# Linear attention in a macaron block: probability products of the first queries contract the first keys only, as 64x64 tiles

### What does this kernel compute?

```python
Q = _phi((x @ Wq).reshape(b, t, H, DH)).transpose(0, 2, 1, 3)
K = _phi((x @ Wk).reshape(b, t, H, DH)).transpose(0, 2, 1, 3)
V = (x @ Wv).reshape(b, t, H, DV).transpose(0, 2, 1, 3)
KV = jnp.einsum('bhti,bhtj->bhtij', K, V)
S = jnp.cumsum(KV, axis=2)
z = jnp.cumsum(K, axis=2)
num = jnp.einsum('bhti,bhtij->bhtj', Q, S)
den = jnp.maximum(jnp.einsum('bhti,bhti->bht', Q, z), EPS_DEN)[..., None]
out = (num / den).transpose(0, 2, 1, 3).reshape(b, t, H * DV)
return out @ Wo
```

### What was edited?

Inside a chunk of 128 keys and 128 queries, the first 64 queries see only the first 64 keys. Before, both halves of the queries contract all 128 keys, with zeros where the mask is. Now the second half still contracts 128 keys, in eight matmuls of a pair, and the first half contracts 64 keys, in eight matmuls of 64x64 tiles. For that the position of the first keys alternates by chunk (`early_key`), which a permuted identity (`swap`) does while the rows are turned, and the mask changes its order with it. The eight small matmuls are issued as two groups of four, each over all four quarters of the array. The part of the earlier chunks and the first group now stand ahead of the scores, the second group and the eight large ones behind them. In the scores of the first pair, the second keys now meet 64 queries in place of 128.

```diff
-                for c in (0, 2, 1, 3):
-                    for h in ((0, 1), (1, 0))[c // NH]:
-                        t = queries_after(b, p, c, h)
-                        s, to = slice(c * P + h * HEAD, c * P + (h + 1) * HEAD), slice(h * HEAD, (h + 1) * HEAD)
+                for c in range(NC):
+                    early = early_key(c)
+                    for h in (early, 1 - early):
+                        s, to = slice(c * P + h * HEAD, c * P + (h + 1) * HEAD), half(h)
+                        t = slice(c * P, (c + 1) * P) if h == early else s
...
-            def attend(b, p):
+            def first_keys(b, p, swapped, done=None):
+
+                pe.wait_ge(masked, b * (2 * NP) + 2 * p + 2)
+                for c in (0, 2, 1, 3):
+                    e, kr, qr = early_key(c) ^ swapped, half(early_key(c)), half(early_row(c))
+                    last = pe.matmul(av_rows[qr, e, c, 0:HEAD + 1], probs[kr, p % 2, e, c, kr],
+                                     v_aug[kr, c, p, e, 0:HEAD + 1], start=False, stop=(done is av_filled),
+                                     skip_group_check=True)
+                if done is not None:
+                    last.then_inc(done, 1)
+
+            def all_keys(b, p, done=None):
 
                 for e in range(2):
-                    pe.wait_ge(masked, b * (2 * NP) + 2 * p + e + 1)
-                    for c in range(NC):
-                        for h in range(2):
-                            r = slice(h * HEAD, (h + 1) * HEAD)
-                            last = pe.matmul(av_rows[r, e, c, 0:HEAD + 1], probs[:, p % 2, e, c, r],
-                                             v_aug[:, c, p, e, 0:HEAD + 1],
-                                             start=False, stop=(c == NC - 1), skip_group_check=True)
-                last.then_inc(av_filled, 1)
+                    for c in (0, 2, 1, 3):
+                        kr, qr = half(1 - early_key(c)), half(1 - early_row(c))
+                        last = pe.matmul(av_rows[qr, e, c, 0:HEAD + 1], probs[:, p % 2, e, c, kr],
+                                         v_aug[:, c, p, e, 0:HEAD + 1],
+                                         start=False, stop=(done is not None and c == NC - 1), skip_group_check=True)
+                if done is not None:
+                    last.then_inc(done, 1)
+
+            def attend_last(b, p):
+
+                earlier_chunks(b, p)
+                first_keys(b, p, 0, half_filled)
+                all_keys(b, p)
+                pe.wait_ge(half_filled, b * NP + p + 1)
+                first_keys(b, p, 1, av_filled)
...
+                    if p > 0:
+                        earlier_chunks(b, p - 1)
+                        first_keys(b, p - 1, 0, half_filled)
                     scores(b, p)
                     if late_turn:
                         turn_out(b, p - 2)
                     if p > 0:
-                        earlier_chunks(b, p - 1)
-
-                        attend(b, p - 1)
+
+                        pe.wait_ge(half_filled, b * NP + p)
+                        first_keys(b, p - 1, 1)
+                        all_keys(b, p - 1, av_filled)
                     if p + 1 < NP:
                         keys_values(b, p + 1)
...
-                                      causal[:].unsqueeze(2).to_broadcast([P, 2, NC // 2, P]),
+                                      causal[:].unsqueeze(1).to_broadcast([P, NC // 2, 2, P]),
```

More of the change, by code:

```diff
@@ L96, in token_parts @@
             return parts
-        ident = sb("ident", [P, P])
+        turns_and_swap = sb("turns_and_swap", [P, P + HEAD])
+        ident, swap = turns_and_swap[:, 0:P], turns_and_swap[:, HEAD:P + HEAD]
         causal = sb("causal", [P, 2, P])
@@ L201, in macaron_kernel @@
         ones_set = sem("ones_set")
+        swap_set = sem("swap_set")
         w_hi_set = sem("w_hi_set")
@@ L234, in macaron_kernel @@
         av_filled = sem("av_filled")
+        half_filled = sem("half_filled")
         den_max_set, rden_set = sem("den_max_set"), sem("rden_set")
@@ L243, in macaron_kernel, with early_key, early_row, half @@
         x3_stored = sem("x3_stored")
+        def early_key(c):
+            return c % 2
+        def early_row(c):
+            return c // NH
+        def half(i):
+            return slice(i * HEAD, (i + 1) * HEAD)
         def turned_to(p):
@@ L304, in _ @@
         def _(pool):
-            pool.memset(ident[:], 0.0).then_inc(fills, 1)
+            pool.memset(ident, 0.0).then_inc(fills, 1)
             pool.memset(causal[:, 0, :], LARGEST).then_inc(fills, 1)
             pool.wait_ge(fills, 2)
-            pool.affine_select(out=ident[:], in_=ident[:], compare_op=ALU.not_equal, fill=1.0, base=0,
+            pool.affine_select(out=ident, in_=ident, compare_op=ALU.not_equal, fill=1.0, base=0,
                                pattern=[[-1, P]], channel_multiplier=1).then_inc(consts, 1)
@@ L322, in _ @@
             pool.memset(neg_half[:], -0.5).then_inc(fills, 1)
+            pool.tensor_copy(turns_and_swap[:, P:P + HEAD], turns_and_swap[:, 0:HEAD]).then_inc(swap_set, 1)
             pool.memset(v_aug[:, :, :, :, HEAD:HEAD + 1], 1.0).then_inc(ones_set, 1)
@@ L412, in _ @@
             pe.wait_ge(w_sign_set, 1)
-            pe.transpose(avs[:, 0, 0:P], w_sign[:], ident[:]).then_inc(signT_filled, 1)
+            pe.transpose(avs[:, 0, 0:P], w_sign[:], ident).then_inc(signT_filled, 1)
             def mx_free(turn, name):
@@ L418, in mx_free, with by_keys @@
                     pe.wait_ge(mx_drained, turn.mx(name) - 1)
+            def by_keys(norm, c):
+                return swap if norm == "ln1" and early_key(c) != early_row(c) else ident
             def turn_rows(turn, name, norm, b):
@@ L424, in turn_rows @@
                 for c in range(NC):
-                    last = pe.transpose(mx[:, c * P:(c + 1) * P], rows[norm][:, c * P:(c + 1) * P], ident[:])
+                    last = pe.transpose(mx[:, c * P:(c + 1) * P], rows[norm][:, c * P:(c + 1) * P], by_keys(norm, c))
                 last.then_inc(mx_filled, 1)
@@ L454, in turn_y @@
                 for c in range(NC):
-                    last = pe.transpose(mx[:, c * P:(c + 1) * P], yT[:, c * P:(c + 1) * P], ident[:])
+                    last = pe.transpose(mx[:, c * P:(c + 1) * P], yT[:, c * P:(c + 1) * P], ident)
                 last.then_inc(mx_filled, 1)
@@ L562, in between_batches @@
                     turn_rows(turn, "mlp_T", "ln2", turn.late)
-                earlier_chunks(b - 1, NP - 1)
-                attend(b - 1, NP - 1)
+                attend_last(b - 1, NP - 1)
                 project_v(b, 0)
@@ L597, in turn_out @@
                 for c in range(NC):
-                    last = pe.transpose(turned_to(p)[:, c * P:(c + 1) * P], o_rows[:, c, :], ident[:])
+                    last = pe.transpose(turned_to(p)[:, c * P:(c + 1) * P], o_rows[:, c, :], ident)
                 last.then_inc(out_turned, 1)
@@ L604, in turn_k @@
                 for c in range(NC - 1):
-                    last = pe.transpose(pr_k[:, c * P:(c + 1) * P], kT[:, p % 3, c * P:(c + 1) * P], ident[:])
+                    last = pe.transpose(pr_k[:, c * P:(c + 1) * P], kT[:, p % 3, c * P:(c + 1) * P], ident)
                 last.then_inc(k_turned, 1)
@@ L633, in scores @@
                     pe.wait_ge(masked, b * (2 * NP) + 2 * (p - 1) + 2)
-                for c in (0, 2, 1, 3):
-                    for h in ((0, 1), (1, 0))[c // NH]:
-                        t = queries_after(b, p, c, h)
-                        s, to = slice(c * P + h * HEAD, c * P + (h + 1) * HEAD), slice(h * HEAD, (h + 1) * HEAD)
+                for c in range(NC):
[3 more added lines that the diff above has]
+                        t = slice(c * P, (c + 1) * P) if h == early else s
                         for e in range(2):
-                            r = slice(e * HEAD, (e + 1) * HEAD)
+                            r = half(e)
                             last = pe.matmul(sc[e][to, t], kT[r, p % 3, s], qT[r, p % 3, t], start=True, stop=True)
-                            if c == NC - 1 and h == 0:
+                            if c == NC - 1 and h != early:
                                 last.then_inc(scored, 1)
@@ L653, in earlier_chunks @@
                     for h in range(2):
-                        t, to = slice(c * P + h * HEAD, c * P + (h + 1) * HEAD), slice(h * HEAD, (h + 1) * HEAD)
+                        t = slice(c * P + h * HEAD, c * P + (h + 1) * HEAD)
+                        to = half(early_row(c) if h == early_key(c) else 1 - early_row(c))
                         for e in range(2):
-                            r = slice(e * HEAD, (e + 1) * HEAD)
+                            r = half(e)
                             pe.matmul(av_rows[to, e, c, 0:HEAD + 1], qT[r, p % 3, t], state[r, p % 2, c - 1, 0:HEAD + 1],
@@ L658, in earlier_chunks @@
                                       start=(c == 1), stop=False, skip_group_check=True)
[L660 to L665, removed]
```

(33 more changed lines are left out.)

### What does the profiler show before the change?

One profiled execution on the slowest core, in us unless ns is written; L12 is line 12 of the kernel. 1 busy time (PEld: TensorE's weight loads), 2 busy tenths in 40 slices (PEclk: granted clock), 3 DMA queues, 4 the chain that ended last, 5 costly groups with the idle time before them and its releaser, 6 DMA issues.

```text
span 536.6 us, 19177 instructions
## 1 busy us (share of the span) xinstructions
PE 514.2 (96%) x8294; PEld 432.7 (81%) x8294; DVE 408.0 (76%) x1105; ACT 328.8 (61%) x655; POOL 155.8 (29%) x176
## 2 busy tenths in 40 slices
PE   5899999999999999999999999999999999999997
PEld 4677778888888878888888888888888887887876
DVE  5789878697688876887778976879768885677754
ACT  4568565667556575566655765566755657556442
POOL 5105221234031430432204422223403142023322
PEclk9999999999999999999999999999999999999999
DMA  7000000000000000001000000000000000000101
GB/s 229 12 22 3 2 2 23 2 2 3 2 22 2 22 1 23 2 1 24 1 21 3 3 22 1 22 2 4 22 1 2 3 15 8 3 2 2 23 0 40
DMA packets 11906, 8.10 MB, mean 15 GB/s; under 512 B 1456, under 2 KB 11312, under 8 KB 11824
## 3 DMA queue, kind: packets, MB, share of 16 engines
q1 hardware_dynamic: 10992, 6.49, 4.5%
q10 hardware_dynamic: 832, 0.39, 0.3%
HBM read 4.79 MB, written 2.10 MB: 13 GB/s over the span
## 4 chain that ended last, share of the span: by engine, by line
PE 76%; DVE 17%; issue 3%; ACT 2%; POOL 1%; DMA 0%; DVEq 0%
PE avs L674 11%; PE sc L640 8%; PE pr_k L495 7%; PE pr_q L495 6%; PE mx L478 4%; PE sc L495 4%; PE ks L598 4%; PE avs L657 4%; PE avs L495 4%; PE pr_k L605 3%; PE ks L622 3%; DVE probs L1141 3%; PE mx L432 3%; PE mx L449 2%; PE mx L447 2%
## 5 line engine op out<-in xcount | busy, mean ns | idle before, releaser
L356 POOL TENSOR_TENSOR oT_lo<-oT,oT_hi 128x512 fp32r<-128x512 f32 x63 | 84.4, 1340 | 167.8 <-ACT oT L968 167.8
L1141 DVE TENSOR_TENSOR probs<-sc,causal 128x512 f32<-128x512 f32 x128 | 82.1, 683 | 7.5 <-PE sc L640 7.0
L674 PE MATMUL avs<-v_aug,probs 128*64 128x65 f32 x2048 | 73.8, 225 | 0.0
L1125 DVE SCALAR_TENSOR_TENSOR qT<-e_q,r_q 128x512 f32<-128x512 f32 x64 | 44.5, 695 | 33.7 <-ACT r_q L943 33.7
L674 PEld LDWEIGHTS avs<-v_aug,probs 128*64 128x64 f32 x2048 | 64.9, 138 | 4.4
L1125 DVE SCALAR_TENSOR_TENSOR kT<-e_k,r_k 128x512 f32<-128x512 f32 x64 | 44.2, 690 | 27.9 <-ACT r_k L936 27.9
L942 ACT ACTIVATE e_q<-pr_q 128x512 f32<-128x512 f32 x64 | 38.4, 600 | 34.6 <-PE pr_q L495 34.6
L640 PE MATMUL sc<-qT,kT 64*64 64x128 f32 (+1 forms) x2048 | 59.3, 253 | 0.0
L640 PEld LDWEIGHTS sc<-qT,kT 64*64 64x64 f32 x2048 | 48.7, 133 | 12.2 <-issue 11.9
L954 ACT ACTIVATE k_rows<-pr_k 128x384 f32<-128x384 f32 x64 | 31.5, 492 | 33.4 <-PE pr_k L605 33.4
L960 ACT ACTIVATE state<-ks 128x65 f32<-128x65 f32 x64 | 14.5, 227 | 58.0 <-PE ks L622 57.4
(11 more groups left out here) (237 smaller groups left out, 1183.7 us busy)
## 6 DMA issues: line engine op xcount, KB each, us to landing
x_in<-in_L_attn_x SPq DMA_DIRECT2D x15, 64.0 KB, 2.4
x_in<-in_L_attn_x SPq DMA_DIRECT2D x7, 128.0 KB, 2.1
out<-x SPq DMA_DIRECT2D x7, 128.0 KB, 2.3
out<-x SPq DMA_DIRECT2D x14, 64.0 KB, 2.6
w_raw<-in_L_attn_Wv SPq DMA_DIRECT2D x1, 512.0 KB, 5.0
w_raw<-in_L_attn_Wk SPq DMA_DIRECT2D x1, 512.0 KB, 5.6
w_raw<-in_L_attn_Wq SPq DMA_DIRECT2D x1, 512.0 KB, 6.4
wo_raw<-in_L_attn_Wo SPq DMA_DIRECT2D x1, 512.0 KB, 6.3
```

The source lines that it names most:

```text
L356: pool.tensor_tensor(oT_lo[:, p, :], oT[:, p % 2, :], oT_hi[:, p, :].bitcast(F32), ALU.subtract) \
L674: last = pe.matmul(av_rows[r, e, c, 0:HEAD + 1], probs[:, p % 2, e, c, r], v_aug[:, c, p, e, 0:HEAD + 1], start=False, stop=(c == NC - 1), ...
L1125: dve.scalar_tensor_tensor(to[:, p % 3, :], e[:], 1.0, r[:], ALU.min, ALU.add).then_inc(phi_set, 1)
L1141: dve.tensor_tensor(probs[:, p % 2, e, :, :].rearrange("p (n m) t -> p n m t", n=2), sc[e][:].rearrange("p (n m t) -> p n m t", n=2, t=P), ...
```

### How long did it take before?

| what | value |
|---|---|
| time, median of 3 | 538.97 us (538.96 to 539.94) |
| time of the profiled execution | 538.83 us |
| span of the profiled execution | 536.6 us |
| PE busy | 514.2 us (96%) |
| VectorE (DVE) busy | 408.0 us (76%) |
| ScalarE (ACT) busy | 328.8 us (61%) |
| GpSimd (POOL) busy | 155.8 us (29%) |
| chain that ended last | PE 76%, DVE 17%, issue 3%, ACT 2%, POOL 1% |
| probs times values, PE | 73.8 us, 2048 records |

### What was expected?

TensorE was taken to bound most slots: six attends at 0.30 us less 0.4 us leave 1.4 us a batch, 9.8 us in seven; with the first pair's scores, 539.0 - 10.5 gives about 528.5 us, range 523 to 535.

### Faster or slower?

The edit hardly moved the run time (-0.2%).

The changed kernel took 538.22 us, median of 20 runs, against 539.96 us, median of 20 runs of the kernel before beside it. The ratio is 0.998, with a 95% interval of 0.9972 to 0.9989: faster, by 0.2% where 2% was forecast. In the trace after (539.49 us, span 537.7) the halved clock cost 1.2 us before the first keys-times-values matmuls, and the trace before has none of it, so the two traces are compared stretch by stretch.

What follows compares the result with a forecast made beforehand.

Steps and rivals of the forecast that it cites:

- The step that failed: Seven later batches: VectorE holds the path only from mid slot 4 until slot 6, swallowing just slot 5's saving.
- The half microsecond by which the scores come later: Scores come some 0.48 us later in the slot; in slot 4 VectorE's stretch then starts about 0.4 us later.
- This one term: Slot 7 and the stretch to the next batch: TensorE's saving of 0.30 us per product counts fully, -0.60 us a batch.
- The first batch and the end: First batch: chain runs along VectorE's masks and normalisations, so no gain counted; the end got no term.
- The saving in a slot: Slots bound by TensorE: probabilities-times-values records fall from 1.08 to 0.78 us, giving back 0.30 us.
- Slots 4 to 6: VectorE's stretch starts about 0.4 us later in slot 4, slot 5's saving is swallowed, slot 6 saves 0.30 us.
- The first pair's narrower scores: First pair of each batch: narrower scores add perhaps 1 us in all, partly taken by an extra shape change and wait.
- The way to the other side: All 56 slots: later mask makes VectorE's path wait, about 0.1 us net loss each, near 544 us; slower given 0.07.

### Why was the prediction wrong?

- **Main cause.** The change saves TensorE time and puts 0.63 us of matmuls (earlier chunks 0.51, first small group 0.12) ahead of the scores. A batch has eight slots, 0 to 7, one for each pair of heads. From slot 4 until the next batch VectorE sets, or all but sets, the time: first with its own work behind the mask of slot 4, then with a loop of scores, mask, division, turn of the result and next scores. The later scores lengthen both. So 0.23 us saved in a slot that TensorE bounds came back as 0.25 us lost in slot 6, 0.27 us from slot 7 to the next batch, some 1.5 us in slot 7 of each of the first two batches and 0.7 us up to the last matmul. With the reordering alone, and no small tile, the kernel took 544.2 us, ratio 1.0093; with the new order kept only in slots 1 to 3, and small tiles everywhere, 534.0 us, ratio 0.990; with both changes in all slots 538.2 us, ratio 0.998.
- **The step that failed** is that VectorE holds the path only from the middle of slot 4 until slot 6, so that slot 7 and the stretch between batches would pay the full 0.30 us of each of their two products. They were taken for TensorE's since the chain of the kernel before runs through TensorE there. But its timeline has the division in slot 6 ending at 310.29 and the turn that needs it beginning at 310.44, and 0.15 us is also what lies between them in the changed kernel, where TensorE stands waiting: VectorE's loop had no room at all there, and 0.10 us at the turn between batches (division ended 314.50, turn 314.75). The half microsecond by which the scores come later was charged once, at slot 4; the loop charges for it in each slot, with 4.45 us in place of 4.21 from the scores of slot 6 to those of slot 7. This one term was wrong by 0.87 us a batch (-0.60 forecast, +0.27 found).
- **The first batch and the end** were set to nothing. The first batch was rightly seen as VectorE's, but not that the new order lengthens its slot 7: in the first two batches the scores of that slot had not waited for the division, and now they stand behind the earlier chunks, which do. The first batch lost 1.03 us, and the second, forecast to gain 1.4 us, lost 0.67 us. The end lost 0.99 us, 0.68 us of it up to the last matmul by the same loop; with the reordering alone the end lost 0.2 us, and no run tests the rest by itself.
- **The saving in a slot** was 0.30 us in the forecast and 0.23 us measured. The small tiles ran at the forecast 15 ns a record (0.12 us for eight); the sixteen large records took 0.62 us, not 0.54.
- **Slots 4 to 6** came out near the forecast in sum: +0.10 us forecast (VectorE's work starts 0.4 us later in slot 4, slot 6 saves 0.3 us), +0.02 us found in an average batch. Counted from the end of slot 3, the mask of slot 4 came 0.47 us later, but the turn in slot 6, where this is paid, only 0.25 us.
- **The first pair's narrower scores** did save 0.20 us in slot 0, but slot 1 gave 0.03 us where 0.23 was due: there the sign matmuls wait for ScalarE, whose chain starts from projections ahead of the scores, so the saving turned into that wait. This is read from the chain, and no run tested it by itself.
- **The way to the other side** that was named (the late mask makes VectorE's loop the path, and the kernel ends near 544 us) was the right mechanism. It was placed in all 56 slots; slots 1 to 3 had about 2 us of room and stayed TensorE's, so their gains made up for the losses elsewhere, with 0.07 us left over from the first batch to the end.

The Trainium skill, TensorEngine Tiling (Array Packing), Tiling Modes, says that changing the tiling mode drains TensorE. The traces agree: the same eight 64x64 records took 0.12 us behind 64x64 work and 0.28 us behind 128x64 work.

### What carries over to other kernels?

Before moving work ahead of the instruction that feeds another engine, look up in each kind of slot how long the result of that engine's loop lies ready before it is used, and take off what the handover takes where the engine does wait: here a slot whose chain was all TensorE used the result 0.15 us after it was ready, and 0.15 us was the handover. A saving that needs a new order belongs only in the slots that have room for it; here the same tiles gave 0.2% with the new order in all slots and 1.0% with it in three of them. Small tiles paid where they stood beside other work of the same shape: a slot's small tiles saved 0.23 us, while a change of shape cost 0.15 us and an uncovered wait between the two small groups 0.31 us.

### What did the runs show of the hardware?

One VectorE instruction (kT, 128x512, two inputs in SBUF) took 1.75 us in place of 0.68 in the second batch of the kernel with small tiles and the scores first. It started at 112.92, just behind a GpSimd subtraction of two SBUF tensors that started at 112.85 and ran 1.27 us. In the kernel before, in the same batch, VectorE's instruction came first, at 112.81, took 0.68 us, and GpSimd's from 112.85 took 1.78. So the later of the two waited for the other, and a shift of 0.1 us decided which. With the reordering alone VectorE's took 1.65 us there, with the new order only in slots 1 to 3 it took 1.75 us, both behind GpSimd's. The Trainium skill, GPSIMD Engine Reference, Specifications, names contention of the two engines' SBUF interfaces when VectorE has two SBUF inputs; the traces agree, at 1.1 us of delay for VectorE.

In the profiled execution of the changed kernel TensorE's granted clock was 0.50 (1.2 GHz) from 13 to 16 us, and the passes of 128x512 took 0.63 us there, 0.39 us at full clock. TensorE had waited 1.49 us for VectorE just before 13.53. The kernel before waited 1.56 us at the same place and kept the full clock in its profiled execution, so that idle time alone does not decide it. By the first keys-times-values matmuls the halved clock had cost 1.2 us. The kernel with the scores first and nothing between its two small groups shows the same fall, to 0.50 from 14 to 17 us; the traces of the other kernels keep the full clock there.
